# Eight PSUM banks of a two-layer attention, dealt out anew among four uses

### What does this kernel compute?

```python
# layer 0: two causal attentions, their difference, a norm per head
att1 = softmax(where(causal, einsum('bhqd,bhkd->bhqk', q1, k1) * scale, -inf))
att2 = softmax(where(causal, einsum('bhqd,bhkd->bhqk', q2, k2) * scale, -inf))
y = einsum('bhqk,bhkd->bhqd', att1 - lam * att2, v)        # v has 16 channels a head
y = (y - mean(y)) / sqrt(var(y) + EPS) * (1.0 - LAMBDA_INIT)
s = y.transpose(0, 2, 1, 3).reshape(B, T, 2 * C) @ c_w
x = x + s * silu(ffn)
...
# layer 1: one attention over a window of 128 keys, v has 8 channels a head
scores = where(valid, einsum('bhtd,bhtwd->bhtw', q, kw), 0.0) / sqrt(D)
s = (einsum('bhtw,bhtwd->bhtd', softmax(scores), vw).reshape(B, T, C)) @ wo.T + bo
x = x + s * silu(ffn)
```

### What does the change do?

Each layer names how many banks each use has. Layer 0 has 1 general bank, 3 for the scores of the maxima (S), 3 for those of the exponentials (T) and 1 for weighed values (Y); layer 1 has 2, 2, 3 and 1. The bank of a half-unit becomes its running number modulo the count, and each wait before writing asks for the use that many banks ago.

```diff
--- before.py
+++ after.py
@@ -792,6 +792,7 @@
         AHEAD = 4
         SPLIT = {8: (0,), 9: (1,), 10: (2,)}
         SPLIT_AHEAD = 3
+        G_BANKS, S_BANKS, T_BANKS, Y_BANKS = 1, 3, 3, 1
     else:
         ORDER = (("rows", 0), ("out", 1), ("qk0", 1), ("qk1", 2), ("turn00", 2), ("shift", 3), ("turn01", 3), ("v", 5))
         DIVIDE = {4: 0}
@@ -799,6 +800,7 @@
         AHEAD = 3
         SPLIT = {3: (0, 1), 5: (2,)}
         SPLIT_AHEAD = 3
+        G_BANKS, S_BANKS, T_BANKS, Y_BANKS = 2, 2, 3, 1
     SLOT = dict(ORDER)
     NAMES = [n for n, _ in ORDER]
     USES = len(NAMES)
@@ -908,12 +910,15 @@
         block = ctx.enter_context(nc.Block())
 
         stack = R.stack
-        G = [R.ps[:, i, :] for i in range(2)]
-        s_bank, t_bank = ([R.ps[:, 2 * u + i, :] for i in range(2)] for u in (1, 2))
-        Y = [R.ps[:, 6 + i, :].rearrange("p (f s) -> p f s", f=2) for i in range(2)]
+        assert BANKS % S_BANKS == 0 and BANKS % T_BANKS == 0
+        S_FROM, T_FROM, Y_FROM = G_BANKS, G_BANKS + S_BANKS, G_BANKS + S_BANKS + T_BANKS
+        G = [R.ps[:, i, :] for i in range(G_BANKS)]
+        s_bank = [R.ps[:, S_FROM + i, :] for i in range(S_BANKS)]
+        t_bank = [R.ps[:, T_FROM + i, :] for i in range(T_BANKS)]
+        Y = [R.ps[:, Y_FROM + i, :].rearrange("p (f s) -> p f s", f=2) for i in range(Y_BANKS)]
 
         def bank_of(step, name):
-            return G[use(step if isinstance(step, int) else FIRST_FULL, name) % 2]
+            return G[use(step if isinstance(step, int) else FIRST_FULL, name) % G_BANKS]
 
         def wait(eng, s, value):
 
@@ -1089,7 +1094,7 @@
         def _(pe):
             def general(step, name):
 
-                lone_wait(pe, g_free, use(step, name) - 1)
+                lone_wait(pe, g_free, use(step, name) + 1 - G_BANKS)
                 return bank_of(step, name)
 
             def project_qk(step, b, i):
@@ -1138,7 +1143,7 @@
                     fine, mask = one_block(P), R.mask_diag_q[:, 0:2, :]
                 else:
                     fine, mask = two_blocks, R.mask_late_q[:]
-                ins = score_matmul(j, s_bank[i], i, per, SHIFT_ROW, fine, mask,
+                ins = score_matmul(j, s_bank[(2 * n + i) % S_BANKS], i, per, SHIFT_ROW, fine, mask,
                                    lambda m: q[:, h0 + m, late * P:(late + 1) * P], lambda m: k[:, h0 + m, 0:w])
                 if j == per + 1:
                     ins.then_inc(s_full, 1)
@@ -1164,7 +1169,7 @@
                     h0 = group * 4
                     fine, mask = one_block(0), R.mask_diag_k[:]
                     left, right = (lambda m: k[:, h0 + m, P:SEQ]), (lambda m: q[:, h0 + m, P:SEQ])
-                ins = score_matmul(j, t_bank[i], 1 - i, per, HALF, fine, mask, left, right)
+                ins = score_matmul(j, t_bank[(2 * n + i) % T_BANKS], 1 - i, per, HALF, fine, mask, left, right)
                 if j == per + 1:
                     ins.then_inc(t_full, 1)
                 return ins
@@ -1177,12 +1182,12 @@
                     b, m = ahead
                     if m == 0 and i == 0:
                         pe.wait_ge(stacked, b * LOADS + LOADS)
-                    lone_wait(pe, s_free, b * BANKS + (2 * m + i - 1))
+                    lone_wait(pe, s_free, b * BANKS + (2 * m + i + 1 - S_BANKS))
                 if now:
                     if n == 0 and i == 0:
 
                         pe.wait_ge(shift_in, step * SHIFTS + SHIFTS)
-                    lone_wait(pe, t_free, step * BANKS + (2 * n + i - 1))
+                    lone_wait(pe, t_free, step * BANKS + (2 * n + i + 1 - T_BANKS))
                 for j in range(6):
                     if ahead:
                         scores_for_max(j, r + 1 if n + AHEAD < UNITS else r + 2, m, i)
@@ -1195,13 +1200,13 @@
                 if part == 0:
                     pe.wait_ge(t_free, b * BANKS + 6 * (g + 1))
 
-                    lone_wait(pe, y_free, b * GROUPS + (g - 1))
+                    lone_wait(pe, y_free, b * GROUPS + (g + 1 - Y_BANKS))
                 pr = probs[:, g % 2]
                 for late in range(2):
                     for j in range(STRIPS):
                         h = group * 8 + part * 4 + j
                         i, m = 1 - j // 2, j % 2
-                        strip = Y[g % 2][j * VW:(j + 1) * VW, part, :]
+                        strip = Y[g % Y_BANKS][j * VW:(j + 1) * VW, part, :]
                         if not late:
                             at = i * 512 + m * SEQ
                             nc.tensor.matmul(strip, v[p][:, 0, h, :], pr[:, part, at:at + SEQ], start=True, stop=False)
@@ -1310,12 +1315,12 @@
                     lone_wait(act, weighed, b * (2 * GROUPS) + 2 * (n // 3 - 1))
                 for i in range(2):
                     act.wait_ge(t_full, b * BANKS + (2 * n + i + 1))
-                    nc.scalar.activation(probs[:, (n // 3) % 2, n % 3, i * 512:(i + 1) * 512], t_bank[i], ACT.Exp, scale=SCALE).then_inc(t_free, 1)
+                    nc.scalar.activation(probs[:, (n // 3) % 2, n % 3, i * 512:(i + 1) * 512], t_bank[(2 * n + i) % T_BANKS], ACT.Exp, scale=SCALE).then_inc(t_free, 1)
 
             def copy_weighed(b, g):
                 act.wait_ge(weighed, b * (2 * GROUPS) + 2 * (g + 1))
 
-                nc.scalar.copy(weighed_t[:, g // 2, g % 2, :, :], Y[g % 2]).then_inc(y_free, 1)
+                nc.scalar.copy(weighed_t[:, g // 2, g % 2, :, :], Y[g % Y_BANKS]).then_inc(y_free, 1)
 
             def log_stat(b):
 
@@ -1421,7 +1426,7 @@
                     h0 = i * SLOTS + (r - 2 * late) * heads
                     dve.wait_ge(s_full, b * BANKS + (2 * n + i + 1))
                     by_half = maxima[:, late, :].rearrange("p (h a) -> p h a", a=A)
-                    nc.vector.tensor_reduce(by_half[:, h0:h0 + heads, a], s_bank[i].rearrange("p (m k) -> p m k", k=P * (late + 1)),
+                    nc.vector.tensor_reduce(by_half[:, h0:h0 + heads, a], s_bank[(2 * n + i) % S_BANKS].rearrange("p (m k) -> p m k", k=P * (late + 1)),
                                             AX.X, ALU.max).then_inc(s_free, 1)
 
             def negate(b, p):
```

### What did one profiled run look like?

One profiled execution on the slowest core, in us unless ns is written; L12 is line 12 of the kernel. 1 busy time (PEld: TensorE's weight loads), 2 busy tenths in 40 slices (PEclk: granted clock), 3 DMA queues, 4 the chain that ended last, 5 costly groups with the idle time before them and its releaser, 6 DMA issues. The chain is left out here.

```text
span 1353.5 us, 38128 instructions
## 1 busy us (share of the span) xinstructions
PE 1071.2 (79%) x12376; PEld 808.5 (60%) x12376; DVE 809.8 (60%) x1668; ACT 799.8 (59%) x1892; POOL 615.5 (45%) x918
## 2 busy tenths in 40 slices
PE   4359998588999798899987344999857888978885
PEld 3349998355565455556554244999824655655553
DVE  4676664568777577777751357666436664755641
ACT  4845555057777677777776342655514665656663
POOL 6256553023455456555665416655303242444443
PEclk9999999579999899999998555999958898989997
DMA  6402222322332222232200340222212122222210
GB/s 181 113 24 69 70 69 47 93 56 58 85 77 58 58 57 65 67 85 68 57 20 9 94 109 16 71 69 68 55 47 63 44 64 66 55 62 64 52 48 20
DMA packets 144615, 86.43 MB, mean 64 GB/s; under 512 B 16547, under 2 KB 138037, under 8 KB 144469
## 3 DMA queue, kind: packets, MB, share of 16 engines
q1 hardware_dynamic: 135828, 66.72, 18.9%
q0 software_dynamic: 8640, 17.71, 5.6%
HBM read 30.06 MB, written 15.60 MB: 34 GB/s over the span
## 5 line engine op out<-in xcount | busy, mean ns | idle before, releaser
L1424 DVE TENSOR_REDUCE at_maxima<-ps 128x2 f32<-128x512 f32 (+1 forms) x576 | 371.7, 683 | 226.3 <-PE ps L1117 223.9
L1313 ACT ACTIVATE at_probs<-ps 128x512 f32<-128x512 f32 x576 | 320.8, 598 | 108.8 <-PE ps L1117 104.2
L1116 PE MATMUL ps<-tables 64*128 64x256 bf16 (+1 forms) x2304 | 229.6, 260 | 128.9 <-DMA stack<-at_pieces 62.3
L1117 PE MATMUL ps<-stack 62*128 62x256 bf16 (+3 forms) x3072 | 265.6, 255 | 2.4 <-issue 2.4
L717 ACT ACTIVATE ex_hid<-ps,ex_w 128x128 f32<-128x128 f32 x568 | 162.0, 368 | 120.3 <-PE ps L690 111.2
L1116 PEld LDWEIGHTS ps<-tables 64*128 64x128 bf16 x2304 | 91.7, 96 | 229.7 <-issue 193.9
L646 POOL DMA_INDIRECT ex_rows<-xn_rows,ex_ids_now x142 | 143.7, 1012 | 110.4 <-PE ps L681 68.7
L1117 PEld LDWEIGHTS ps<-stack 62*128 62x128 bf16 (+1 forms) x3072 | 167.1, 99 | 13.7 <-issue 2.6
L750 DVE COPY ex_w<-weights 128x1156 f32 x142 | 109.3, 769 | 103.8 <-issue 102.8
L1005 POOL DMA_INDIRECT at_chosen_y<-list_out,at_slot x128 | 130.1, 1017 | 55.3 <-issue 29.0
L690 PE MATMUL ps<-ex_rowsT,ex_w 128*128 128x128 f32 x1136 | 154.8, 281 | 0.0
(11 more groups left out here) (188 smaller groups left out, 1504.2 us busy)
## 6 DMA issues: line engine op xcount, KB each, us to landing
stack<-at_pieces SPq DMA_DIRECT2D x192, 128.0 KB, 2.7
stack<-at_pieces SPq DMA_DIRECT2D x192, 64.0 KB
list_out<-ex_result SPq DMA_DIRECT2D x142, 64.0 KB, 1.5
weights<-in_L_w SPq DMA_DIRECT2D x4, 1024.0 KB, 5.6
weights<-in_L_w SPq DMA_DIRECT2D x16, 256.0 KB, 6.6
xn_rows<-xn SPq DMA_DIRECT2D x8, 512.0 KB, 3.3
ex_rows<-xn_rows,ex_ids_now POOLq DMA_INDIRECT x142, 2.6
x<-in_L_attn_x SPq DMA_DIRECT2D x4, 512.0 KB, 6.1
```

What stands on the lines that cost most here:

```text
L1116: return nc.tensor.matmul(fine(bank, j), R.eye[tile, j, :], mask[tile], start=(j == 0), stop=True, skip_group_check=(j > 0))
L1117: return nc.tensor.matmul(bank[:, j - 2, :], left(j - 2)[tile], right(j - 2)[tile], start=False, stop=True, skip_group_check=True)
L1313: nc.scalar.activation(probs[:, (n // 3) % 2, n % 3, i * 512:(i + 1) * 512], t_bank[i], ACT.Exp, scale=SCALE).then_inc(t_free, 1)
L1424: nc.vector.tensor_reduce(by_half[:, h0:h0 + heads, a], s_bank[i].rearrange("p (m k) -> p m k", k=P * (late + 1)), AX.X, ALU.max).then_inc ...
```

### How long did it take before?

| | before |
|---|---|
| median of 3 runs | 1351.77 us |
| the profiled execution, span | 1353.5 us |
| TensorE matmul busy | 1071.2 us (79%) |
| VectorE busy | 809.8 us (60%) |
| ScalarE busy | 799.8 us (59%) |
| GpSimd busy | 615.5 us (45%) |
| reductions to maxima, line 1424 | 576 of 683 ns |
| exponentials, line 1313 | 576 of 598 ns |

### Did it help?

Change in run time: -1.4%.

The changed kernel took 1333.32 us (median of 4 runs, 1329.54 to 1337.30) against 1352.30 us (4 runs) for the one before: a ratio of 0.9858, 95% interval 0.9831 to 0.9886, or 19 us less. The forecast was 1336 us, in a range of 1321 to 1353.

What follows compares the result with a forecast made beforehand. TensorE was taken to set the pace in layer 0's full steps; 1.4 us of waits saved less 0.3 us for the single general bank gives 1.1 us a step, about 16 us over some 15 steps: 1336 us, range 1321 to 1353.

Steps and rivals of the forecast that it cites:

- standing 2.15 us a step behind the readers of its banks: Layer 0's full steps: TensorE waits for the maxima's reduction and the exponential, some 2.15 us a step.
- 19.8 us of those waits to the maxima and 10.5 us to the exponentials: Layer 0: TensorE's waits in 400 us of full steps, 19.8 us behind reductions and 10.5 us behind exponentials.
- two thirds of 2.15 us: Layer 0: a third bank forgives one late reduction or exponential, removing 1.4 us of waits a step.
- The price of the single general bank: Layer 0, second query/key product and turned shift: waiting for ScalarE's copy and cast costs an estimated 0.3 us a step.
- The way to a slower kernel that the forecast named: Layer 0: ten general uses a step each expose some 0.3 us of copy; about 1364 us, chance of slower 0.14.
- the 16 us forecast: Layer 0's full steps: 1.1 us net gain a step over some 15 steps, about 16 us in all.
- The forecast of next to nothing: Layer 1: TensorE waited for no exponential there, so the third exponential bank brings next to nothing.
- GpSimd's chain for the head norm: Behind TensorE: the chain has little slack and may keep part of the 32 us possible if all waits went.

Runs made afterwards that it cites:

- two each, new code: The changed kernel's code with two banks for every use in both layers, as in the kernel before: 1355.56 us, ratio 0.9998.

### Why was the prediction right?

**The main cause.** The gain is that of the third bank for the maxima's scores in layer 0. With that bank, two banks each for the general products and the exponentials and one for the weighed values, the kernel took 1335.34 us, 0.9854 of its time before (0.9834 to 0.9874), against 1333.32 us and 0.9858 for the whole change. TensorE writes the maxima's scores and must wait until VectorE has reduced the bank that it wants; VectorE, which also splits the next batch's projections (two subtractions of 1.2 us and a cast of 0.67 us in a step) and divides the weighed values, is late for some reductions. Banks full of scores are what lets TensorE go on meanwhile. A full step fell from 28.41 to 27.38 us.

**Where in the step it went.** A step writes 24 half-units, in each one bank of scores for the maxima and one for the exponentials. From the semaphore events that tell of a full bank, us from one half-unit to another, medians of six steps:

```
half-units            0-5    5-13   13-19   19-24    a step
before                5.79   8.34    7.20    7.06     28.4
maxima's bank alone   6.64   7.34    7.20    5.99     27.2
the whole change      7.16   7.34    7.16    5.70     27.4
two each, new code    5.79   8.31    7.20    7.05     28.4
```

Near the end of the step, where the subtractions lie, TensorE gets 1.4 us ahead with the whole change, and pays them back at the start of the next, where it waits 1.04 us for the reduction that the last subtraction has held up. That wait has moved, not gone. The lasting 1.0 us comes from the stretch of half-units 5 to 13, where before the banks filled 0.82 to 0.95 us after the end of the needed reduction in six of nine half-units, and TensorE was led by VectorE one bank at a time, mostly without an idle time long enough to be listed.

**What bounds the kernel where the change acts.** The forecast had TensorE setting the pace of layer 0 and standing 2.15 us a step behind the readers of its banks, and that holds: with four banks for the maxima TensorE's regular waits for its readers' banks fell to 0.5 us a step, and the step to 26.9 us (medians). It gave 19.8 us of those waits to the maxima and 10.5 us to the exponentials, from the list of waits; that step was wrong. Of the four regular waits a step only one, of 0.44 us, was for an exponential. Beside the maxima's third bank, the exponentials' took 0.84 us a step of waits behind exponentials away and the waits behind reductions grew by as much: a step took 27.38 us with it and 27.26 without. With four banks for the maxima and two for the exponentials the waits listed behind exponentials fell from 19.2 to 3.1 us in 380 us of steps, and the kernel took 0.9832 of the time before. What the exponentials' bank gives beside only two for the maxima was not measured.

**How much of the waits would go.** The forecast took two thirds of 2.15 us, 1.4 us a step, by the rule that a bank more forgives one late reader. The step lost 1.0 us net and the listed waits hardly fell: 24.4 us behind the two readers in 380 us, against 29.5 us before in the same window. The size was near by luck: the lasting gain lies where waits were too short to be listed, and the listed ones, from which the forecast worked it out, mostly moved. The Trainium skill, page Perfetto Trace Analysis, section Optimization Strategy, says that the same gap repeating on the engine that should be saturated can mean that there isn't enough SBUF or PSUM for the next tile. The trace agrees, with the same 0.86 us at the same half-unit in step after step; which use lacked the bank had to be read from the semaphore event that was needed.

**The price of the single general bank.** Forecast as 0.3 us in every step before the turned shift. The wait is there, 3.4 us in 13 steps, but with the single general bank alone the full steps took 28.33 us against 28.41: the waits for the banks that follow it take it up. What the forecast missed is the filling of the pipeline, where projections follow one another with nothing between: they waited 1.31, 1.25 and 2.39 us for ScalarE, the first scores came 4.3 us later, and the kernel took 1.0024 of its time (1.0008 to 1.0040), 3.2 us. That this is near the 4.5 us that 0.3 us in 15 steps would make is luck. The way to a slower kernel that the forecast named, ten uses with some 0.3 us each in every step, didn't come: in the steps of the kernel with the single general bank alone only the one use waits, and with four banks for the maxima a second, the next query/key product behind ScalarE's copy of `v`, 3.8 us in twelve times.

**Ahead of the first step** the maxima's third bank gains what the general one loses, and more: the first bank of scores to be exponentiated was full at 285.8 us before, at 280.6 us with the maxima's bank alone, and at 283.6 us with the whole change. There TensorE writes maxima's scores alone, and no scores for the exponentials. In all, the changed kernel reached the first gate (VectorE's product of `silu` and `ffn`, once a batch) 4.0 us earlier, of 18.1 us between the two profiled executions; the forecast, made of full steps alone, had no term for it. Between the first and the last gate of layer 0 it gained 13.3 us, near the 16 us forecast.

**Layer 1.** The forecast of next to nothing agrees with the traces, 284.4 us before and 282.7 after between its first and last gate, within the 281.8 to 287.2 us of kernels with layer 1 unchanged. It isn't shown more finely: with layer 1 put back the ratio was 0.9875 (0.9829 to 0.9920).

**What holds the next bank back.** The forecast named GpSimd's chain for the head norm as having little slack. In the changed kernel TensorE waits 4.3 us in seven steps for its rows, and with four banks for the maxima 13.1 us in eleven. Part of that chain has become longer (below).

**Open.** How much of the steady 1.0 us each of VectorE's pauses causes, the division or the three parts of the split, was not tried. The single bank for weighed values was never alone; it stands in the kernel with three banks for the maxima and two for the exponentials, which loses nothing by it that can be seen. The exponentials' third bank was never alone either.

### What carries over to other kernels?

When one engine feeds several readers through buffers, find for each wait the event that the program asks for (the semaphore's count, and with it the instruction of so many uses ago) and compare its end with the start of the waiting engine: here the distance was 0.10 to 0.14 us behind ScalarE and 0.30 to 0.39 us behind VectorE, again and again, and at the longest wait it named another engine than the list did. The buffer that paid here went to the reader that has other long work between its reads; one more for the other reader moved waits from it to the first and saved nothing, even where a list of waits is long behind it. Look at the filling of a pipeline apart from its steady steps: a use that is well spaced there can be back to back here.

### What did the runs show of the hardware that was not expected?

GpSimd's gathers (the DMA_INDIRECT into `chosen_y`) became slower although nothing in them changed: 1017 ns in the mean before, 1150 after. Of the kernel before:

```profile
L1005 POOL DMA_INDIRECT at_chosen_y<-list_out,at_slot x128 | 130.1, 1017 | 55.3 <-issue 29.0
```

The four gathers of a step last 1.0, 0.94, 0.94 and 1.10 us in the mean in layer 0 before, and 1.01, 0.94, 1.73 and 1.38 us after. The timelines show what has moved, before and then after:

```profile
509.80 0.94 POOL L1005 DMA_INDIRECT at_chosen_y<-list_out,at_slot  x1 [0.30 <-issue]
...
510.18 1.21 DVE L1406 TENSOR_TENSOR at_whole<-at_whole,at_pieces 128x1024 f32<-128x1024 f32 x1
...
511.04 1.16 POOL L1005 DMA_INDIRECT at_chosen_y<-list_out,at_slot  x1 [0.30 <-issue]
...
512.51 0.67 DVE L1409 CAST at_pieces<-at_whole 128x1024 bf16<-128x1024 f32 x1
```

```profile
554.28 1.21 DVE L1411 TENSOR_TENSOR at_whole<-at_whole,at_pieces 128x1024 f32<-128x1024 f32 x1
554.34 1.97 POOL L1010 DMA_INDIRECT at_chosen_y<-list_out,at_slot  x1 [0.30 <-issue]
...
556.61 1.50 POOL L1010 DMA_INDIRECT at_chosen_y<-list_out,at_slot  x1 [0.30 <-issue]
556.62 0.67 DVE L1414 CAST at_pieces<-at_whole 128x1024 bf16<-128x1024 f32 x1
```

Before, the third gather had run for 0.38 us of its 0.94 when VectorE's subtraction of two SBUF inputs began. After, it starts 0.06 us behind it and takes 1.97 us; the fourth starts with the cast and takes 1.50 us. Over layer 0 the gathers that began so with the subtraction took 2.00 us in the mean (12 of them) and those with the cast 1.49 us (12), against 0.98 us for the other 40. A subtraction that began 0.38 us into a gather, as before, left it at 0.94 us. The Trainium skill, page GPSIMD Engine Reference, section Specifications, says that GpSimd's SBUF interfaces are shared with VectorE and contended by VectorE's instructions with two SBUF inputs or in a mode that uses two ports. That the subtraction has two SBUF inputs agrees with it; that the cast runs in such a mode no run here shows. It costs about 1.1 us of GpSimd's chain in a step (5.06 us for the four gathers against 4.00), the chain that TensorE has begun to wait for.
